# An attention and expert block: up products and logits from the centred x1, the deviation put into the router's weights, weights read from PSUM

## The chip, the cores and the metric

The kernel runs on one Trainium2 chip, on all 8 cores at once. Core c takes batch c/2 and one half of its 256 queries, so each core has 128 query rows and no core waits for another. The metric is the device time of the slowest core in microseconds.

## The reference

With x of shape 4 x 256 x 128, all in fp32:

```
x1 = x + attention(layernorm(x), ctx, ctx, mask)      # 16 heads of 8, output projection with bias
x2 = layernorm(x1)                                    # (x1 - mean) / sqrt(var + 1e-5)
score  = sigmoid(x2 @ gate_w.T)                       # 32 experts
choice = score + gate_bias                            # 4 groups of 8; the 2 groups with the largest top-2 sums stay
top 8 of the choices left; weight = 2.5 * score / (sum of the 8 scores + 1e-20)
y = x1 + sum over the 8 experts of weight * (silu(x2 @ gate.T) * (x2 @ up.T)) @ down.T
       + shared expert (128 hidden units, without a weight)
```

Each expert has 64 hidden units. Since the second layer norm has no scale of its own, x2 of a row is the centred x1 of that row times one number, rstd2.

## The kernel before

Every core computes all experts for its 128 rows. The hidden units of the 32 experts, 2048, lie in 16 weight tiles of 128 columns, and the shared expert is a 17th. A tile of hidden units holds 4 units of each expert, so one 128 x 128 array of weights (unit of the tile by row) serves all 16 tiles. The tiles are worked on in six groups, `FFN_GROUPS`: group 0 is the shared expert (one tile), groups 1 to 3 have four tiles each, groups 4 and 5 two each. A matmul in fp32 shows in the trace as two passes, so a group of four tiles has 8 entries.

The code is written by hand for each engine, and each engine works through its list in order. An engine waits for another through a semaphore with a fixed count; there is no scheduler. On VectorE, `link` makes the next instruction wait for the one before, where it reads its result.

The stretch around the change begins when attention is done. TensorE (lines 436 to 443) adds up the turned, centred x1 in PSUM out of centred inputs (`x1cT`), and then x1 itself (`proj_done`). VectorE copies `x1cT` to SBUF (line 718), then takes the statistics of x1 (lines 720, 721). GpSimd adds epsilon and raises to the power -0.5 (lines 270, 272), which gives `rstd2`, one number for each row. TensorE spreads and transposes it (`turn_deviations`, line 448), and VectorE multiplies it into `x1cT`, which gives `x2T` (line 724). `logits` (line 453) is made of x2T. Meanwhile TensorE makes the up products of groups 1 and 2 (`EARLY`) out of `x1cT`, so without rstd2; the transpose of the deviation is put between their tiles. All other up products and all gate products are made of x2T.

The router follows: ScalarE takes the exponential of the negated logits (line 603), and VectorE does a chain of small operations on 32 columns or fewer (lines 743 to 768), up to `wfin`, the weights spread over the 4 units of each expert. In this chain the shared expert's product is put in (line 736), followed by the group mask `gmask` (line 757) and the masked choices `cmask` (line 758). TensorE transposes `wfin` into PSUM (`spread_weights`, line 494, put between the tiles of up group 4). VectorE multiplies it by the turned rstd2 for the early groups (`early_wb`, line 776); ScalarE copies it to SBUF (`wb`, line 610) for GpSimd.

The hidden values are silu(gate) * up * weight. This work is divided among three engines. Group 1: ScalarE copies the up product to SBUF (line 598), GpSimd multiplies by the gate (line 276), VectorE by the weights (line 729). Group 2: both products on VectorE (lines 736, 729). Groups 3 to 5: GpSimd multiplies gate by weights (line 282), VectorE by the up product in PSUM (line 736). The down products (`down`, line 503) add up all groups in one bank of PSUM, and VectorE adds x1 (line 789). The gate products go round a ring of three PSUM banks (`FFN_RING`); GpSimd can't read PSUM in this kernel, so its operands are copied to SBUF first.

The order of TensorE is: up 1, up 2, logits, gate 0, up 0, gate 1, gate 2, gate 3, up 3, gate 4, up 4, gate 5, down 0, up 5, down 1 to 5.

## Time and profile before

| | |
|---|---|
| time, median of 3 runs | 54.68 us |
| the three runs | 45.4, 54.78, 54.68 us |
| span of the profiled execution, core 6, the slowest | 43.7 us |
| spans of the eight cores | 42.4 to 43.7 us |
| time that fits the profiled execution (span and what lies around it) | 45.4 us |
| TensorE busy | 37.3 us, 85% |
| VectorE busy | 25.2 us, 58% |
| ScalarE busy | 19.2 us, 44% |
| GpSimd busy | 9.9 us, 23% |
| last weights landed (issued at 4.54, 14.0 us to landing) | 18.5 us after the start |

The span counts from the first to the last instruction of a core, the time also what lies around them. No time is given for the profiled execution alone; of the three runs only one is near its span. Busy shares are averages over the whole span. TensorE's matmuls overlap, so that 85% busy does not mean that it has no room. Rows of the timeline are groups of like instructions: the start of the first, the time from there to the end of the last, and how many there are. PEld is TensorE's loading of weights, which runs beside the matmuls.

### The profile page before, as it was taken

Reading aid. Unit: us, or ns where it says so; the run is one execution under the profiler, and the core shown is the slowest. Engines: PE = TensorE matmul, PEld = TensorE weight load, DVE = VectorE, ACT = ScalarE, POOL = GpSimd, SP = SyncE. Lnnn points to the kernel's source line nnn. Section 1 sums busy time; section 2 is a strip of 40 time slices with the busy share of each in tenths; the row PEclk is TensorE's granted clock in tenths of the full one; section 3 lists DMA queues with packets and bytes.
Section 4 is the critical chain, followed back from the end, with each engine's and each line's share of the span. In section 5 each row is a group of like instructions: output and inputs, shape, how many; then the busy total and the mean of one; then the engine's idle time right before and its main releaser. Section 6 shows DMA issues by size and latency. Waiting matters only on the chain.

```text
span 43.7 us, 759 instructions; the slowest of 8 cores (42.4 to 43.7 us)
## 1 busy us (share of the span) xinstructions
PE 37.3 (85%) x265; PEld 27.3 (62%) x265; DVE 25.2 (58%) x70; ACT 19.2 (44%) x61; POOL 9.9 (23%) x19
## 2 busy tenths in 40 slices
PE   3997418999999999999999997999999679779900
PEld 1421205985546775556677676989999479579700
DVE  0000546644786999559559224224899899995020
ACT  0940031545561998699922420268995007000000
POOL 5600095040000500000002300510046006993000
PEclk9999998556999999999999999999999999999999
DMA  0049798999999996000000000000000000000002
GB/s 0 2 169 382 114 169 233 396 350 335 342 334 342 366 342 215 16 0 15 0 0 0 7 0 0 0 0 0 7 0 15 0 0 0 0 0 0 0 0 60
DMA packets 1588, 4.61 MB, mean 105 GB/s; under 512 B 176, under 2 KB 944, under 8 KB 1200
## 3 DMA queue, kind: packets, MB, share of 16 engines
q1 hardware_dynamic: 1440, 4.29, 32.4%
q10 hardware_dynamic: 144, 0.26, 1.6%
q8 instruction: 2, 0.03, 0.3%
q14 instruction: 2, 0.02, 0.1%
HBM read 4.49 MB, written 0.07 MB: 104 GB/s over the span
## 4 chain that ended last, share of the span: by engine, by line
PE 59%; DVE 21%; DMA 9%; issue 4%; POOL 1%; ACT 0%; DVEq 0%; POOLq 0%
PE t_ps L317 10%; DMA x_sb<-in_x 9%; PE o_ps L345 9%; PE s_ps L295 8%; PE o_ps L503 7%; PE s_ps L289 5%; PE t_ps L486 5%; DVE hid L729 4%; DVE gmask L757 2%; PE m_ps L360 2%; PE o_ps L380 2%; PE t_ps L357 2%; PE t_ps L360 2%; PE o_ps L357 1%; POOL rstd L252 1%
## 5 line engine op out<-in xcount | busy, mean ns | idle before, releaser
L554 ACT ACTIVATE prob<-s_ps,minus_top 128x256 f32<-128x256 f32 x16 | 7.4, 484 | 0.5 <-DVE minus_top L649 0.5
L654 DVE TENSOR_REDUCE minus_top<-s_ps 128x2 f32<-128x512 f32 x7 | 4.8, 688 | 1.2 <-PE s_ps L295 1.2
L317 PE MATMUL t_ps<-q_in,prob 128*128 128x128 f32 x30 | 5.0, 287 | 0.0
L503 PE MATMUL o_ps<-wd_sb,hid 128*128 128x128 f32 x34 | 4.5, 281 | 0.5 <-DVE hid L729 0.5
L462 PE MATMUL s_ps<-x2T,wg_sb 128*128 128x128 f32 x34 | 4.5, 277 | 0.0
L503 PEld LDWEIGHTS o_ps<-wd_sb,hid 128*128 128x128 f32 x34 | 4.0, 191 | 0.8 <-DVE hid L729 0.7
L295 PE MATMUL s_ps<-k_stack,q_stack 24*128 24x256 f32 x16 | 4.3, 340 | 0.0
L662 DVE COPY probT<-t_ps 128x512 f32<-128x512 f32 x5 | 3.4, 687 | 1.4 <-PE t_ps L317 1.4
L345 PE MATMUL o_ps<-probT,v_wide 128*32 128x128 f32 x64 | 4.2, 278 | 0.0
L295 PEld LDWEIGHTS s_ps<-k_stack,q_stack 24*128 24x128 f32 x16 | 2.5, 188 | 2.7 <-issue 2.6
L462 PEld LDWEIGHTS s_ps<-x2T,wg_sb 128*128 128x128 f32 x34 | 4.1, 192 | 0.0
L354 PE MATMUL o_ps<-const-bfloat16-1.0 128*32 128x512 bf16 x8 | 3.4, 605 | 0.8 <-PEq L838 0.8
L317 PEld LDWEIGHTS t_ps<-q_in,prob 128*128 128x128 f32 x30 | 3.1, 141 | 1.4 <-issue 0.8
L282 POOL TENSOR_TENSOR gw_sb<-gate,wb 128x256 f32<-128x256 f32 (+1 forms) x3 | 3.3, 1120 | 2.9 <-ACT wb L610 2.9
L554 ACT ACTIVATION_READ_ACCUMULATOR prob<-s_ps,minus_top 128x1 f32 x16 | 3.4, 216 | 0.0
L289 PE MATMUL s_ps<-bias,identb 128*128 128x512 bf16 (+1 forms) x9 | 3.4, 374 | 0.0
L345 PEld LDWEIGHTS o_ps<-probT,v_wide 128*32 128x32 f32 x64 | 2.6, 109 | 1.0 <-issue 0.7
L624 DVE BATCH_NORM_STATS2 stats<-x_sb 128x6 f32<-128x128 f32 x1 | 0.3, 295 | 4.6 <-DMA x_sb<-in_x 4.6
L606 ACT ACTIVATE gate<-s_ps 128x512 f32<-128x512 f32 (+2 forms) x6 | 2.6, 472 | 0.3 <-PE s_ps L462 0.3
L532 ACT ACTIVATE k_high<-s_ps 128x256 fp32r<-128x256 f32 x2 | 0.8, 384 | 4.5 <-PE s_ps L357 4.5
L266 POOL TENSOR_SCALAR wo_centred<-v_in,wo_mean_var 128x128 f32<-128x128 f32 x1 | 0.6, 604 | 8.8 <-DVE wo_mean_var L682 8.8
L354 PEld LDWEIGHTS o_ps<-const-bfloat16-1.0 128*32 128x32 bf16 x8 | 1.0, 138 | 2.4 <-issue 2.4
(121 smaller groups left out, 60.2 us busy)
## 6 DMA issues: line engine op xcount, KB each, us to landing
wg_sb<-in_wgT SPq DMA_DIRECT2D x1, 1088.0 KB, 8.3
wu_sb<-in_wuT SPq DMA_DIRECT2D x1, 1088.0 KB, 11.0
wd_sb<-in_wdT SPq DMA_DIRECT2D x1, 1088.0 KB, 14.0
k_in<-in_kpack ACTq DMA_DIRECT2D x1, 256.0 KB, 4.2
r_in<-in_rpack SPq DMA_DIRECT2D x1, 256.0 KB, 5.9
q_in<-in_qpack SPq DMA_DIRECT2D x1, 193.0 KB, 3.9
v_in<-in_vpack SPq DMA_DIRECT2D x1, 144.0 KB, 5.8
mask_sb<-in_mask SPq DMA_DIRECT2D x1, 128.0 KB, 3.6
```

The lines of the kernel that those rows point to most:

```text
L282: nc.gpsimd.tensor_tensor(gw_sb[:, k, 0:count * P].rearrange("f (i t) -> f i t", t=P), gate[:, k, 0:count * P].rearrange("f (i t) -> f i t ...
L289: nc.tensor.matmul(place, identb[:, :], bias[:, :].unsqueeze(1).broadcast_to([P, heads, S]), start=True, stop=False, skip_group_check=True)
L295: return nc.tensor.matmul(s_place(u, i), q_stack[rows_of, t, :], k_stack[rows_of, t, :], start=False, stop=True, skip_group_check=True)
L317: last = nc.tensor.transpose(t_place(u, i)[:, c, :], prob[:, u % P_RING, i, c * P:(c + 1) * P], ident)
L345: last = nc.tensor.matmul(o_ps[ROWS * r:ROWS * (r + 1), 0:P], v_wide[:, c, slot, r, :], probT[:, u % P_RING, c, i * P:(i + 1) * P], start= ...
L354: nc.tensor.matmul(bank[0:ROWS, :], ones[:, 0:ROWS], ones, start=True, stop=True, skip_group_check=True)
L462: last = nc.tensor.matmul(g_bank(k)[:, i * P:(i + 1) * P], wg_sb[:, (first + i) * P:(first + i + 1) * P], x2T[:, :], start=True, stop=True)
L503: last = nc.tensor.matmul(o_ps[:, 0:D], hid[:, k, i * P:(i + 1) * P], wd_sb[:, first + i, :], start=(k == 0), stop=(k == NFG - 1 and i == ...
L554: nc.scalar.activation(prob[:, u % P_RING, i, :], s_place(u, i), ACT.Exp, bias=minus_top[:, h:h + 1], accum_out=z[:, h:h + 1]).then_inc(p_ ...
L606: nc.scalar.activation(gate[:, k, 0:count * P], g_bank(k)[:, 0:count * P], ACT.Silu).then_inc(gate_ready, 1)
L654: nc.vector.tensor_reduce(minus_top[:, UH * u:UH * (u + 1)], s_bank(u).rearrange("q (i k) -> q i k", k=S), AX.X, ALU.max, negate=True).the ...
L662: nc.vector.tensor_copy(probT[:, u % P_RING, :, :].rearrange("k c q -> k (c q)"), t_bank(u)).then_inc(pT_dve, 1)
```

## The change

- The up products of all routed groups (1 to 5) and the logits are made of `x1cT`, the centred x1, so none of them waits for the deviation. Only the shared expert's up product and the gate products take x2T.
- The missing factor is put in where each row's number is at hand: the logits' exponential gets `scale=minus_rstd2`, a column of -rstd2, and `wfin` is multiplied by `scaled_rstd2`, 2.5 * rstd2. The early weights and the turned rstd2 in SBUF fall away.
- The projection is now made ahead of the turned copy. `x1cT` is copied by ScalarE, and epsilon is added on VectorE; GpSimd keeps the power.
- PSUM is laid out anew: five routed up products fill the four banks of `s_ps`, the gate products go round two banks of `t_ps`, and each up product stays until it is used.
- TensorE's order becomes: logits, up 1, transposed deviation, up 2 to 5, gate 0, up 0, gate 1, gate 2, transposed weights, gate 3, 4, 5, down 0 to 5.
- VectorE multiplies by the gate and then by the weights for every routed group, reading the weights straight from PSUM (`wb_place`); only the first product of group 3 is GpSimd's. All of this stands behind `wfin` in its list.
- Group mask and masked choice become one operation. The table for Silu is asked for by a dummy operation right behind the exponential.

```diff
@@ -197,14 +199,20 @@
+        x1cT_place, logit_place = t_ps[:, 0, 0:P], t_ps[:, 1, 0:E]
+        rstd2T_place, wb_place = o_ps[:, 0:P], m_ps[:, 0:P]
...
+        UP_ORDER = (1, 2, 3, 4, 5, 0)
+
+        def g_place(k):
+            return t_ps[:, k % GATE_RING, 0:FFN_GROUPS[k][1] * P]
+
+        def u_place(k):
+            if k == 0:
+                return o_ps[:, 2 * P:3 * P]
+            first, count = FFN_GROUPS[k]
+            return s_ps[:, first // 4, first % 4 * P:(first % 4 + count) * P]
...
@@ -267,21 +275,11 @@
             pool.wait_ge(var_ready, 2)
-            nc.gpsimd.tensor_scalar(vareps2[:, :], mean_var2[:, 1:2], EPS, None, ALU.add).then_inc(vareps2_ready, 1)
-            pool.wait_ge(vareps2_ready, 1)
             nc.gpsimd.tensor_tensor(rstd2[:, :], vareps2[:, :], minus_half[:, :], ALU.pow).then_inc(rstd_ready, 1)
             pool.wait_ge(up_copied, 1)
...
+            pool.wait_ge(gate_ready, POOL_GROUP + 1)
+            nc.gpsimd.tensor_tensor(gw_sb[:, POOL_GROUP, :], gate[:, POOL_GROUP, :], up_sb[:, :], ALU.mult).then_inc(pool_gu_ready, 1)
@@ -436,62 +434,45 @@
             pe.wait_ge(xb_centred_ready, 1)
-            nc.tensor.matmul(s_ps[:, 3, 0:P], xb_centred[:, :], ident, start=True, stop=False)
+            nc.tensor.matmul(x1cT_place, xb_centred[:, :], ident, start=True, stop=False)
             pe.wait_ge(oT_ready, 1)
+            nc.tensor.matmul(m_ps[:, 0:D], oT[:, :], wo, start=False, stop=True).then_inc(proj_done, 1)
             pe.wait_ge(wo_centred_ready, 1)
-            nc.tensor.matmul(s_ps[:, 3, 0:P], wo_centred[:, :], oT[:, :], start=False, stop=True).then_inc(x1cT_ps, 1)
-            nc.tensor.matmul(m_ps[:, 0:D], oT[:, :], wo, start=False, stop=True).then_inc(proj_done, 1)
+            nc.tensor.matmul(x1cT_place, wo_centred[:, :], oT[:, :], start=False, stop=True).then_inc(x1cT_ps, 1)
...
             def logits():
-                pe.wait_ge(x2T_ready, 1)
...
+                nc.tensor.matmul(logit_place, x1cT[:, :], gw, start=True, stop=True).then_inc(logit_ready, 1)
...
+                if k == 1:
+                    pe.wait_ge(eneg_ready, 1)
+                if k >= GATE_RING:
+                    pe.wait_ge(gate_ready, k - GATE_RING + 1)
...
-                    last = nc.tensor.matmul(u_bank(k)[:, i * P:(i + 1) * P],
+                    last = nc.tensor.matmul(u_place(k)[:, i * P:(i + 1) * P],
                                             wu_sb[:, (first + i) * P:(first + i + 1) * P],
-                                            (x1cT if k in EARLY else x2T)[:, :], start=True, stop=True)
+                                            (x1cT if k else x2T)[:, :], start=True, stop=True)
...
             def spread_weights():

                 pe.wait_ge(wfin_ready, 1)
-                nc.tensor.transpose(m_ps[:, 0:P], wfin[:, :, :].rearrange("t e i -> t (e i)"),
+                pe.wait_ge(x1_ready, 1)
+                nc.tensor.transpose(wb_place, wfin[:, :, :].rearrange("t e i -> t (e i)"),
                                     ident).then_inc(wb_ps, 1)
@@ -505,20 +486,23 @@
-            for k in EARLY:
+            pe.wait_ge(x1cT_ready, 1)
+            logits()
+            pe.wait_ge(d_wu, 16)
+            up_product(1)
+            turn_deviations()
+            for k in range(2, NFG):
                 up_product(k)
-            logits()
+            pe.wait_ge(d_wg, 16)
+            pe.wait_ge(x2T_ready, 1)
             gate_product(0)
             up_product(0)
-            for k in range(1, 4):
+            gate_product(1)
+            gate_product(2)
+            spread_weights()
+            for k in range(3, NFG):
                 gate_product(k)
-            up_product(3)
-            gate_product(4)
-            up_product(4)
-            gate_product(5)
-            down(0)
-            up_product(5)
-            for k in range(1, NFG):
+            for k in range(NFG):
                 down(k)
@@ -591,23 +575,22 @@
-            act.wait_ge(var_ready, 2)
+            act.wait_ge(x1cT_ps, 1)
+            nc.scalar.activation(x1cT[:, :], x1cT_place, ACT.Copy).then_inc(x1cT_ready, 1)
+
+            act.wait_ge(stats2_ready, 1)
             nc.scalar.activation(x1[:, :], m_ps[:, 0:D], ACT.Copy).then_inc(x1_ready, 1)

-            act.wait_ge(u_ready, 1)
-            nc.scalar.activation(up_sb[:, :], u_bank(EARLY[0]), ACT.Copy).then_inc(up_copied, 1)
-
-            act.wait_ge(x2T_ready, 1)
-            nc.scalar.activation(rstd2T[:, :], o_ps[:, 0:P], ACT.Copy).then_inc(rstd2T_ready, 1)
             act.wait_ge(logit_ready, 1)
-            nc.scalar.activation(eneg[:, :], m_ps[:, 0:E], ACT.Exp, scale=-1.0).then_inc(eneg_ready, 1)
+            act.wait_ge(minus_rstd2_ready, 1)
+            nc.scalar.activation(eneg[:, :], logit_place, ACT.Exp, scale=minus_rstd2[:, :]).then_inc(eneg_ready, 1)
+            nc.scalar.activation(tiny[:, :], ones[:, 0:1], ACT.Silu)
+
+            act.wait_ge(u_ready, UP_ORDER.index(POOL_GROUP) + 1)
+            nc.scalar.activation(up_sb[:, :], u_place(POOL_GROUP), ACT.Copy).then_inc(up_copied, 1)
             for k, (_, count) in enumerate(FFN_GROUPS):
                 act.wait_ge(g_ready, k + 1)
-                nc.scalar.activation(gate[:, k, 0:count * P], g_bank(k)[:, 0:count * P], ACT.Silu).then_inc(gate_ready, 1)
-                if k == 3:
-
-                    act.wait_ge(early_wb_ready, 1)
-                    nc.scalar.activation(wb[:, :], m_ps[:, 0:P], ACT.Copy).then_inc(wb_ready, 1)
+                nc.scalar.activation(gate[:, k, 0:count * P], g_place(k), ACT.Silu).then_inc(gate_ready, 1)
@@ -714,29 +697,34 @@
-            dve.wait_ge(x1cT_ps, 1)
-            nc.vector.tensor_copy(x1cT[:, :], s_ps[:, 3, 0:P]).then_inc(x1cT_ready, 1)
             dve.wait_ge(proj_done, 1)
-            link(nc.vector.bn_stats(stats2[:, :], m_ps[:, 0:D]))
-            nc.vector.bn_aggr(mean_var2[:, :], stats2[:, :]).then_inc(var_ready, 1)
+            nc.vector.bn_stats(stats2[:, :], m_ps[:, 0:D]).then_inc(stats2_ready, 1)
+            dve.wait_ge(stats2_ready, 1)
+            link(nc.vector.bn_aggr(mean_var2[:, :], stats2[:, :]))
+            nc.vector.tensor_scalar(vareps2[:, :], mean_var2[:, 1:2], EPS, None, ALU.add).then_inc(var_ready, 1)
+            dve.wait_ge(rstd_ready, 2)
+            nc.vector.tensor_scalar(minus_rstd2[:, :], rstd2[:, :], -1.0, None, ALU.mult).then_inc(minus_rstd2_ready, 1)
+            scaled = nc.vector.tensor_scalar(scaled_rstd2[:, :], rstd2[:, :], ROUTED_SCALING, None, ALU.mult)
             dve.wait_ge(x1cT_ready, 1)
             dve.wait_ge(rstd2T_ps, 1)
-            nc.vector.tensor_tensor(x2T[:, :], x1cT[:, :], o_ps[:, 0:P], ALU.mult).then_inc(x2T_ready, 1)
-
...
+            def by_weights(k):

                 count = FFN_GROUPS[k][1]
+                nc.vector.tensor_tensor(hid[:, k, 0:count * P].rearrange("f (i t) -> f i t", t=P),
+                                        gw_sb[:, k, 0:count * P].rearrange("f (i t) -> f i t", t=P),
+                                        wb_place.unsqueeze(1).broadcast_to([P, count, P]), ALU.mult).then_inc(hid_ready, 1)
+
+            def by_up(dst, k, done):
                 count = FFN_GROUPS[k][1]
                 dve.wait_ge(u_ready, UP_ORDER.index(k) + 1)
+                dve.wait_ge(gate_ready, k + 1)
+                nc.vector.tensor_tensor(dst[:, k, 0:count * P], u_place(k), gate[:, k, 0:count * P],
                                         ALU.mult).then_inc(done, 1)
...
+            link(scaled)
             dve.wait_ge(eneg_ready, 1)
-            dve.wait_ge(gate_ready, 1)
-            by_up(hid, gate[:, 0, :], 0, hid_ready)
-            link(nc.vector.tensor_scalar(gmask[:, :], gleft[:, 0:NG], TAKEN, None, ALU.is_equal))
-            link(nc.vector.tensor_tensor(cmask[:, :].rearrange("p (g e) -> p g e", e=GE),
-                                         choice[:, :].rearrange("p (g e) -> p g e", e=GE),
-                                         gmask[:, :].unsqueeze(2).broadcast_to([P, NG, GE]), ALU.mult))
+            link(nc.vector.scalar_tensor_tensor(out=cmask[:, :].rearrange("p (g e) -> p g e", e=GE),
+                                                in0=gleft[:, 0:NG].unsqueeze(2).broadcast_to([P, NG, GE]), scalar=TAKEN,
+                                                in1=choice[:, :].rearrange("p (g e) -> p g e", e=GE),
+                                                op0=ALU.is_equal, op1=ALU.mult))

@@ -765,24 +751,22 @@
-            nc.vector.tensor_scalar(wfin[:, :, :], wsel[:, :].unsqueeze(2).broadcast_to([P, E, IT]), ROUTED_SCALING,
-                                    winv[:, :], ALU.mult, ALU.mult).then_inc(wfin_ready, 1)
-
-            dve.wait_ge(gate_ready, EARLY[1] + 1)
-            by_up(gw_sb, gate[:, EARLY[1], :], EARLY[1], gu_ready)
-
+            nc.vector.tensor_scalar(wfin[:, :, :], wsel[:, :].unsqueeze(2).broadcast_to([P, E, IT]), winv[:, :],
+                                    scaled_rstd2[:, :], ALU.mult, ALU.mult).then_inc(wfin_ready, 1)
+
+            by_up(hid, 0, hid_ready)
+            by_up(gw_sb, 1, gu_ready)
+            by_up(gw_sb, 2, gu_ready)
             dve.wait_ge(wb_ps, 1)
-            dve.wait_ge(rstd2T_ready, 1)
-            nc.vector.tensor_tensor(early_wb[:, :], m_ps[:, 0:P], rstd2T[:, :], ALU.mult).then_inc(early_wb_ready, 1)
-            dve.wait_ge(early_wb_ready, 1)
+            dve.wait_ge(gu_ready, 2)
+            by_weights(1)
+            by_weights(2)
             dve.wait_ge(pool_gu_ready, 1)
-            by_weights(hid, gw_sb, early_wb, EARLY[0], hid_ready)
-            dve.wait_ge(gu_ready, 1)
-            by_weights(hid, gw_sb, early_wb, EARLY[1], hid_ready)
-
-            for k in range(3, NFG):
-                dve.wait_ge(gw_ready, k - 2)
-                by_up(hid, gw_sb[:, k, :], k, hid_ready)
+            by_weights(3)
+            for k in range(4, NFG):
+                by_up(gw_sb, k, gu_ready)
+                dve.wait_ge(gu_ready, k - 1)
+                by_weights(k)
```

## Rows read from the trace of the kernel before

**Rows 1.** The page: its first line, and granted TensorE clock in 40 slices of the span.
```profile
span 43.7 us, 759 instructions; the slowest of 8 cores (42.4 to 43.7 us)
...
PEclk9999998556999999999999999999999999999999
```

**Rows 2.** Chain of waits from 29.84 us on: start us, us, what.
```profile
29.84 0.21 ACT eneg L603
...
30.07 0.19 DVE eneg L743
...
32.19 0.29 DVE hid L736
32.48 1.09 DVE gmask L757
...
33.59 0.20 DVE cmask L758
...
36.68 1.77 DVE hid L729
...
38.50 2.96 PE o_ps L503 x24
...
41.48 0.29 DVE y_sb L789
```

**Rows 3.** Timeline, two stretches: start us, us, engine, line, operation, tiles, count, [idle before].
```profile
5.14 0.15 DVE L626 TENSOR_SCALAR vareps<-mean_var 128x1 f32<-128x1 f32 x1
...
6.03 0.53 DVE L628 TENSOR_SCALAR xn<-x_sb,mean_var,rstd 128x128 f32<-128x128 f32 x1 [0.74 <-POOL rstd L252]
...
26.85 0.29 DVE L718 COPY x1cT<-s_ps 128x128 f32<-128x128 f32 x1 [0.58 <-PE s_ps L442]
27.08 0.30 DVE L720 BATCH_NORM_STATS2 stats<-m_ps 128x6 f32<-128x128 f32 x1
27.26 1.19 PEld L486 LDWEIGHTS t_ps<-x1cT,wu_sb 128*128 128x128 f32 x10 [0.41 <-issue]
...
27.41 0.18 DVE L721 BATCH_NORM_AGGREGATE mean_var<-stats 128x2 f32<-128x6 f32 x1
27.63 0.28 ACT L595 ACTIVATE x<-m_ps 128x128 f32<-128x128 f32 x1 [2.21 <-DVE mean_var L721]
27.68 0.23 POOL L270 TENSOR_SCALAR vareps<-mean_var 128x1 f32<-128x1 f32 x1 [3.30 <-DVE mean_var L721]
28.00 0.57 POOL L272 TENSOR_TENSOR rstd<-vareps,minus_half 128x1 f32<-128x1 f32 x1
...
28.62 0.32 PE L448 MATMUL o_ps<-q_in,rstd 128*128 128x128 f32 x1
...
29.05 0.29 DVE L724 TENSOR_TENSOR x2T<-x1cT,o_ps 128x128 f32<-128x128 f32 x1 [1.46 <-PE o_ps L448]
...
30.06 2.76 PEld L462 LDWEIGHTS s_ps<-x2T,wg_sb 128*128 128x128 f32 x24
...
32.26 1.27 POOL L276 TENSOR_TENSOR gw_sb<-gate,up_sb 128x512 f32<-128x512 f32 x1 [3.69 <-ACT gate L606]
...
34.96 0.28 DVE L768 TENSOR_SCALAR wfin<-wsel,winv 128x128 f32<-128x128 f32 x1
```

**Rows 4.** Groups of instructions kept apart by form: busy us and mean ns of one.
```profile
L554 ACT ACTIVATE prob<-s_ps,minus_top 128x256 f32<-128x256 f32 x16 | 7.4, 484 | 0.5 <-DVE minus_top L649 0.5
...
L606 ACT ACTIVATE gate<-s_ps 128x512 f32<-128x512 f32 x3 | 1.8, 595 | 0.3 <-PE s_ps L462 0.3
...
L282 POOL TENSOR_TENSOR gw_sb<-gate,wb 128x512 f32<-128x512 f32 x1 | 1.5, 1464 | 2.9 <-ACT wb L610 2.9
...
L736 DVE TENSOR_TENSOR hid<-t_ps,gw_sb 128x256 f32<-128x256 f32 x2 | 0.8, 425 | 0.3 <-POOL gw_sb L282 0.3
L736 DVE TENSOR_TENSOR gw_sb<-t_ps,gate 128x512 f32<-128x512 f32 x1 | 0.7, 683 | 0.0
```

**Rows 5.** Line 729 by itself: duration ns as minimum/median/maximum, first and last start.
```profile
L729 DVE TENSOR_TENSOR hid<-gw_sb,early_wb x2: 692/1226/1759, 36.1 to 36.7; 128x512 f32<-128x512 f32 x2
```

More of the change, by code:

```diff
@@ L44 @@
 NFG = len(FFN_GROUPS)
-EARLY = (1, 2)
-FFN_RING = 3
+GATE_RING = 2
+POOL_GROUP = 3
 MASKED = -float(2**100)
@@ L122, in build @@
         x1, x1cT = sb("x1", [P, D]), sb("x1cT", [P, P])
-        rstd2T, x2T = sb("rstd2T", [P, P]), sb("x2T", [P, P])
+        x2T = sb("x2T", [P, P])
+        minus_rstd2, scaled_rstd2 = sb("minus_rstd2", [P, 1]), sb("scaled_rstd2", [P, 1])
         stats2, mean_var2, rstd2 = sb("stats2", [P, 6]), sb("mean_var2", [P, 2]), sb("rstd2", [P, 1])
@@ L128, in build @@
         gbest, gtake, gleft = sb("gbest", [P, 8]), sb("gtake", [P, 8]), sb("gleft", [P, 10])
-        gmask, cmask = sb("gmask", [P, NG]), sb("cmask", [P, E])
+        cmask = sb("cmask", [P, E])
         ebest, eleft = sb("ebest", [P, 8]), sb("eleft", [P, E])
         wsel, wsum, winv, wfin = sb("wsel", [P, E]), sb("wsum", [P, 1]), sb("winv", [P, 1]), sb("wfin", [P, E, IT])
-        wb, early_wb = sb("wb", [P, P]), sb("early_wb", [P, P])
         gate = sb("gate", [P, NFG, 4 * P])
@@ L150, in build @@
         dve_step = sem("dve_step")
-        var_ready, vareps2_ready, rstd_ready = sem("var_ready"), sem("vareps2_ready"), sem("rstd_ready")
+        stats2_ready = sem("stats2_ready")
+        var_ready, rstd_ready = sem("var_ready"), sem("rstd_ready")
         xn_ready, xnT_ps, xnT_ready = sem("xn_ready"), sem("xnT_ps"), sem("xnT_ready")
@@ L438, in _ @@
             pe.wait_ge(xb_centred_ready, 1)
-            nc.tensor.matmul(s_ps[:, 3, 0:P], xb_centred[:, :], ident, start=True, stop=False)
+            nc.tensor.matmul(x1cT_place, xb_centred[:, :], ident, start=True, stop=False)
             pe.wait_ge(oT_ready, 1)
+            nc.tensor.matmul(m_ps[:, 0:D], oT[:, :], wo, start=False, stop=True).then_inc(proj_done, 1)
             pe.wait_ge(wo_centred_ready, 1)
-            nc.tensor.matmul(s_ps[:, 3, 0:P], wo_centred[:, :], oT[:, :], start=False, stop=True).then_inc(x1cT_ps, 1)
-            nc.tensor.matmul(m_ps[:, 0:D], oT[:, :], wo, start=False, stop=True).then_inc(proj_done, 1)
+            nc.tensor.matmul(x1cT_place, wo_centred[:, :], oT[:, :], start=False, stop=True).then_inc(x1cT_ps, 1)
             def turn_deviations():
                 pe.wait_ge(rstd_ready, 2)
-                nc.tensor.transpose(o_ps[:, 0:P], rstd2[:, :].broadcast_to([P, P]), ident).then_inc(rstd2T_ps, 1)
+                nc.tensor.transpose(rstd2T_place, rstd2[:, :].broadcast_to([P, P]), ident).then_inc(rstd2T_ps, 1)
             def logits():
-                pe.wait_ge(x2T_ready, 1)
-                pe.wait_ge(x1_ready, 1)
-                nc.tensor.matmul(m_ps[:, 0:E], x2T[:, :], gw, start=True, stop=True).then_inc(logit_ready, 1)
+                nc.tensor.matmul(logit_place, x1cT[:, :], gw, start=True, stop=True).then_inc(logit_ready, 1)
             def gate_product(k):
                 first, count = FFN_GROUPS[k]
-                if k == 0:
-                    pe.wait_ge(d_wg, 16)
-                if k >= FFN_RING:
-                    pe.wait_ge(gate_ready, k - FFN_RING + 1)
+                if k == 1:
+                    pe.wait_ge(eneg_ready, 1)
+                if k >= GATE_RING:
+                    pe.wait_ge(gate_ready, k - GATE_RING + 1)
                 for i in range(count):
-                    last = nc.tensor.matmul(g_bank(k)[:, i * P:(i + 1) * P],
+                    last = nc.tensor.matmul(g_place(k)[:, i * P:(i + 1) * P],
                                             wg_sb[:, (first + i) * P:(first + i + 1) * P], x2T[:, :],
@@ L723, in _ @@
             dve.wait_ge(rstd2T_ps, 1)
-            nc.vector.tensor_tensor(x2T[:, :], x1cT[:, :], o_ps[:, 0:P], ALU.mult).then_inc(x2T_ready, 1)
-            def by_weights(dst, src, weights, k, done):
+            nc.vector.tensor_tensor(x2T[:, :], x1cT[:, :], rstd2T_place, ALU.mult).then_inc(x2T_ready, 1)
+            def by_weights(k):
                 count = FFN_GROUPS[k][1]
-                nc.vector.tensor_tensor(dst[:, k, 0:count * P].rearrange("f (i t) -> f i t", t=P),
-                                        src[:, k, 0:count * P].rearrange("f (i t) -> f i t", t=P),
-                                        weights[:, :].unsqueeze(1).broadcast_to([P, count, P]), ALU.mult).then_inc(done, 1)
```

36 lines of the change are left out of this document (4 added, 32 removed).

## The prediction

> **What bounds the kernel now.** I read the spans of the cores first, then the page, then the chain of waits from the projection on, and last the timeline of that stretch. All eight cores do the same work on other queries; the page is that of core 6, whose span is 43.7 us. It shows the TensorE clock granted in part between about 7 and 11 us and in full afterwards [rows 1], so the stretch around the change can be read undisturbed. Until the attention output is projected, TensorE holds the chain, and nothing there is edited. From there the chain runs: deviation on GpSimd, transposed, x2T, logits, exponential, then a VectorE chain of small router steps from 30.07 to the end of wfin at 35.24, then VectorE products, and from 38.50 on 24 down passes of TensorE, with the last addition at 41.48 [rows 2]. Two places in it are remarkable. The group mask, an operation on 4 columns, lies in the chain with 1.09 us, while its engine's other operations of that size take 0.15 [rows 2, 3]. And the second routed product takes 1.76 us where the same form took 0.69 just before it [rows 5]. Both ran beside a big product of GpSimd, the mask beside one of 1.27 us that began at 32.26 [rows 3]: VectorE and GpSimd hindered each other where VectorE took all its tensors from SBUF.
>
> TensorE's own need is small against the stretch. 24 passes start in 2.76 us, so a pass costs (2.76 - 0.19)/23 = 0.112 us and a weight tile, of two passes, 0.223 [rows 3]. The 17 weight tiles need 34 passes each for gate, up and down, logits 2 and the two transposes one each, together 106 passes or 11.8 us; the stage takes from 27.26 to 41.46, 14.2 us [rows 2, 3]. The prize is that 2.4 us.
>
> **The change, part by part**, on the clock of core 6.
>
> Deviation. The projection now comes before the turned copy of x1, so it is ready two passes earlier and the statistics begin at 26.85, when VectorE today begins the copy, instead of 27.08. The aggregate ends 0.51 later, at 27.36; the addition of epsilon costs 0.15 on VectorE in place of 0.23 and a second start on GpSimd; with 0.09 from VectorE to GpSimd the power runs 27.63 to 28.20 instead of 28.00 to 28.57 [rows 3]. That 0.37 us is not cashed: x1cT is now copied by ScalarE (0.28 us, as its other 128x128 copy) from 27.08 to 27.36, not by VectorE until 27.14, so TensorE takes up its work at 27.48 instead of 27.26, and the deviation's transpose stands behind 10 passes (2 logits, 8 up): 27.48 + 1.12 = 28.60, against 28.62 today [rows 3]. x2T stays at 29.05 to 29.34. This edit is worth nothing; its cover is TensorE's queue.
>
> Logits and exponential. Two passes at 27.48 give logits by about 27.9. The exponential waits for the negated deviation (0.15 us behind 28.20, done 28.4) and takes 0.21 today [rows 2]; with a scale read from a column it may take more, but hardly as much as the exponentials of attention, which read their bias from a column, have 256 columns and take 0.48 [rows 4]. It ends by 28.9. But the router's chain stands behind x2T in VectorE's queue, so it starts at 29.37, against 30.07: **0.70 us** saved, bounded by x2T and not by logits. The load of the Silu table, 1.28 us at 30.05 today, now comes right behind it and is over by 30.2, ahead of the first gate product at 31.8: hidden.
>
> Router chain. From 30.07 to the first hidden product at 32.19 it stays as it is, 2.12 us. Then the shared expert's product and the mask, 33.59 - 32.19 = **1.40 us**, leave it [rows 2]; the fused mask and choice costs what cmask cost: bounds 0.15 and 0.20, I take 0.20. The rest, 33.59 to 35.24, is 1.65. GpSimd is idle meanwhile, as its one product left needs gate group 3, which TensorE makes only after wfin. wfin gets two column scalars: 0.28 as now, or up to 0.53 as the normalization early in the trace, which had two [rows 3]. wfin ends at 29.37 + 2.12 + 1.65 = 33.14, 2.1 us earlier.
>
> TensorE. After the transpose (28.71): 24 up passes to 31.40, gate and up of the shared tile to 31.84, gate groups 1 and 2 to 33.63, the weights' transpose (wfin 0.5 earlier, so that even the 0.53 is hidden), its result at 33.96. Gate group 3 starts to 34.64 and ends 34.80, group 4 starts to 35.08. Then a new wait: with two gate banks group 5 needs the Silu of group 3, 0.60 us [rows 4], done at 35.44. TensorE waits 0.4 us there, and the down products are queued behind it: group 5 to 35.93, the first down to 36.15, 32 more passes to 39.73, the last result 39.9.
>
> VectorE. Behind wfin: shared product 0.29, group 1 (its Silu ends 33.6) 33.63 to 34.31, group 2 (Silu ends 34.46) 34.50 to 35.18. Then products with the weights out of PSUM. No row shows this; nearest is a product with one input in PSUM and one in SBUF, 0.68 for 512 columns and 0.42 for 256; below, nothing takes 512 columns faster, above stands the hindered 1.76 [rows 4, 5]. I take 0.68, as the layout is that of the nearest row and only one input uses SBUF. Groups 1 and 2 are done at 35.90 and 36.53. Group 3 waits for GpSimd: 35.44 + 0.1 + 1.27 [rows 3] = 36.83, done 37.55. Groups 4 and 5 take four operations of 0.42 with two handovers of 0.03: 39.2. So VectorE and TensorE arrive together; the last four down passes start at 39.25 and end at 39.9. Removed elsewhere, and all outside the two sums above, are the rescaled weights on VectorE, two copies on ScalarE and three GpSimd products, the largest with 1.46 us [rows 4].
>
> The Trainium skill, VectorE: DVE Perf Modes, section The TRN2 errata, gives a PSUM source 62 cycles at 0.96 GHz more than an SBUF source, 0.065 us. By that the five products would cost 0.32 us more in all and the gain would be an estimated 1.1. The trace speaks against it: 0.68 with PSUM beside 0.69 with SBUF alone [rows 4, 5].
>
> **Sum.** The last addition moves from 41.48 to 39.95, 1.5 us; I keep 0.1 for TensorE restarting behind more waits (a first down pass took 0.38 instead of 0.28), so **1.4 us**. Span 43.7 to 42.3. The three times shown are 45.4, 54.78 and 54.68. Only 45.4, which is 1.7 above the span, is near the profiled execution's own time, and I take it for that; the median 54.68 is 11.0 above the span, and nothing in the trace shows those 9.3 us more. Against its own time the forecast is 44.0. Since two of three executions stand at the upper level, and the time given is a median, I forecast 54.7 - 1.4 = **53.3 us**, and name 44.0 as the place of the same result where executions fall to the lower level.
>
> **Rivals.**
> 1. Handovers and the tail. VectorE now carries all weighting, some 5.4 us behind wfin, with a wait inside each group. If each of the seven handovers cost 0.1 more, or GpSimd's product were drawn out to 1.46 [rows 4], the gain is 0.7 to 0.9: 53.9 (or 44.6), within 2%. For it: VectorE and TensorE arrive within 0.1. Against: the handover behind the mask took 0.02 (33.57 to 33.59) [rows 2].
> 2. In the executions at 54.7 TensorE is granted its lower clock, 1.2 instead of 2.4 GHz, for long stretches. Then every pass is dearer, TensorE reaches the weights' transpose after wfin even today, the 2.1 us saved on the router were hidden anyway, and only the stalls in the tail remain: 0 to 0.6, that is 54.4. For it: 9.3 us is more than a launch's scatter, and the dip of core 6 shows that the clock can fall [rows 1]. Against: both upper times agree within 0.1, and a clock that falls in one stretch would scatter.
> 3. Slower: the weights in PSUM are read dearly. If the five products took 1.76 and, for 256 columns, half of the surplus more, they would add 3 x 1.08 + 2 x 0.5 = 4.2 us, of which 0.3 fall in the wait for GpSimd: 2.5 us slower than before, 57.2 (47.9). It decides from a surplus of 0.35 us for each: (1.4 + 0.3)/5. Against it stands every row with an input in PSUM.
> 4. The change does not do what it says: the chain of the router does not move since x2T is late, say because 34 up passes go ahead. In the order of the queue the transpose comes after 10, so that only the ScalarE copy could be late: the gain falls to 1.1 if it takes 0.3 more; in my range.
>
> **Chances.** Forecast 0.66, rival 1 0.14, rival 2 0.10, rival 3 0.06, rival 4 0.04. About 2%, 1.1 us at the upper level and 0.9 at the lower, is what can be told from no change. Faster by over 2%: 0.66 and a part of rivals 1 and 4, 0.70; slower 0.07; within 0.23. The forecast's own range is 52.6 (all the idle 2.4 us less 0.3) to 53.7 at the upper level. The level itself is uncertain, about one in three for the lower, 43.4 to 44.5, so a range that holds 8 in 10 must reach down to it, and up to the unchanged time: 43.5 to 54.8.
>
> **What would show it.** Right: the router chain starts by 29.4 on core 6's clock, 2.3 us behind the statistics' start as 30.07 is 3.0 behind today; the fused mask takes 0.2; wfin ends before TensorE comes to its transpose; products out of PSUM take 0.68; a wait of 0.4 before gate group 5; GpSimd has one product of 1.27. Wrong: the exponential ending after x2T, a wait at the weights' transpose, products over 0.75, TensorE waiting for hid in groups 3 to 5 by more than 0.3.

## The result, and the profile after

Four executions of the changed kernel took 53.17, 54.04, 54.57 and 53.61 us, median 53.83; the kernel before had 50.04 in the median of four (45.01 to 54.78), a ratio of 1.181 with an interval of 1.151 to 1.211. The ratio rests on 45.4 and 45.01 us of the kernel before and 53.17 and 53.61 us of the changed one, because executions are set aside as slow by the median of a die's four cores, which does not see the one or two cores at a low TensorE clock that each of the latter two had. In the next comparison, with 7 and 11 executions, the medians were 52.66 and 54.17. The cores of the profiled execution tell the rest; columns are span and mean granted clock of each.

```profile
core 0: 40.3 us, clock 1.000
core 1: 41.1 us, clock 1.000
core 2: 51.4 us, clock 0.767
core 3: 40.4 us, clock 1.000
core 4: 41.3 us, clock 1.000
...
```

Seven cores need 40.3 to 41.3 us, where the kernel before needed 42.4 to 43.7 [rows 1]. Core 2 needs 51.4, and the time of the program is its own. The page of core 2 shows where (granted clock in 40 slices of 1.28 us), and the windows of core 2 and of core 4 (stretch and its length, then busy us and instructions of PE, PEld, DVE, ACT and POOL, granted clock, DMA share, GB/s) what TensorE did meanwhile. The clock column is a share of 2.4 GHz, so 0.50 is 1.2 GHz. The first block is core 2, the second core 4.

```profile
PEclk9999975555555555555555559999999999999999
```

```profile
8.00:12.00 4.00, 3.56 (x12) 1.98 (x10) 1.63 (x5) 1.39 (x7) 0.46 (x1) 0.50 0.89 166
12.00:20.00 8.00, 8.00 (x23) 4.49 (x23) 4.33 (x9) 4.42 (x18) 0.61 (x1) 0.50 0.93 341
20.00:30.00 10.00, 10.00 (x45) 6.02 (x46) 4.15 (x6) 4.55 (x19) 0.00 (x0) 0.50 0.01 3
34.00:51.40 17.40, 14.46 (x138) 13.64 (x138) 10.05 (x39) 6.01 (x14) 1.85 (x2) 1.00 0.02 5
```

```profile
8.00:12.00 4.00, 3.68 (x17) 2.19 (x17) 2.66 (x8) 2.31 (x11) 0.45 (x1) 1.00 1.02 336
12.00:16.00 4.00, 4.00 (x24) 2.64 (x23) 3.62 (x9) 3.10 (x14) 0.61 (x1) 1.00 0.98 320
```

From about 7 to 31 us, in projections and attention, core 2 is granted 1.2 GHz: its 12 to 20 us hold 23 matmuls, core 4's half as long a stretch holds 24. None of that code is edited. When the edited stage comes, from 34 us on, the clock is full again. In the trace before, core 6 shows a fall of the same kind [rows 1], but it was over within four slices.

**The edited stage** can therefore be compared in every core. I take core 4 of the changed kernel; the chain of waits from the projection on:

```profile
26.03 0.29 ACT x1cT L579
...
26.36 0.41 PE t_ps L449 x2
26.77 0.97 PE s_ps L466 x8
27.74 0.11 PE o_ps L446
27.85 2.68 PE s_ps L466 x24
...
30.98 1.79 PE t_ps L458 x16
32.77 0.11 PE m_ps L475
32.88 0.91 PE t_ps L458 x8
33.78 0.02 issue
33.80 0.61 ACT gate L593
...
34.46 0.71 PE t_ps L458 x4
35.17 3.81 PE o_ps L484 x34
38.98 0.02 issue
39.00 0.29 DVE y_sb L773
```

The router has left the chain, where it filled most of 29.84 to 36 us before [rows 2]; it is TensorE throughout, but for the copy of x1cT, one Silu and the last addition. The down passes run as a block of 34, where 24 of them stood behind a wait before. Timeline of the same core (start, duration, engine, operation):

```profile
25.81 0.30 DVE L701 BATCH_NORM_STATS2 stats<-m_ps 128x6 f32<-128x128 f32 x1 [0.58 <-PE m_ps L439]
...
26.60 0.57 POOL L278 TENSOR_TENSOR rstd<-vareps,minus_half 128x1 f32<-128x1 f32 x1 [3.27 <-DVE vareps L704]
...
27.45 0.29 ACT L586 ACTIVATE eneg<-t_ps,minus_rstd 128x32 f32<-128x32 f32 x1 [0.98 <-DVE minus_rstd L706]
...
27.96 0.29 DVE L710 TENSOR_TENSOR x2T<-x1cT,o_ps 128x128 f32<-128x128 f32 x1 [0.54 <-PE o_ps L446]
28.17 0.18 DVE L731 TENSOR_SCALAR eneg<-eneg 128x32 f32<-128x32 f32 x1
...
31.65 0.35 DVE L754 TENSOR_SCALAR wfin<-wsel,winv,scaled_rstd 128x128 f32<-128x128 f32 x1
...
34.30 1.28 DVE L715 TENSOR_TENSOR hid<-gw_sb,m_ps 128x512 f32<-128x512 f32 x2
```

From the statistics to the last addition it is 13.19 us here, against 41.48 - 27.08 = 14.40 before [rows 2, 3]. Counted from the product oT, which comes just ahead of the projection, so that the swap of the two products is in it, 14.06 against 15.49: **1.43 us less**. These lengths are the same within 0.02 us in all eight cores of both traces, core 2 included.

### The profile page after: what moved, and what is told of

Its sections match the earlier page's. It is cut to its first block, busy times and chain, and to the rows that moved or that the text cites. A ratio compares the mean times of both kernels' runs of the same rounds, so it can differ in the third digit from the quotient of the medians.

```text
span 51.4 us, 757 instructions; the slowest of 8 cores (40.3 to 51.4 us)
## 1 busy us (share of the span) xinstructions
PE 45.6 (89%) x265; PEld 31.4 (61%) x265; DVE 25.0 (49%) x73; ACT 19.4 (38%) x61; POOL 6.4 (12%) x15
## 4 chain that ended last, share of the span: by engine, by line
PE 75%; DMA 14%; SPq 3%; ACT 2%; issue 1%; DVE 1%
DMA v_in<-in_vpack 14%; PE t_ps L315 13%; PE s_ps L293 12%; PE o_ps L343 10%; PE o_ps L484 7%; PE s_ps L466 7%; PE s_ps L287 7%; PE t_ps L458 7%; PE o_ps L378 2%; PE m_ps L358 2%; PE o_ps L355 2%; ACT gate L593 1%; SPq L241 1%; SPq L239 1%; SPq L240 1%
## 5 line engine op out<-in xcount | busy, mean ns | idle before, releaser
L315 PE MATMUL t_ps<-q_in,prob 128*128 128x128 f32 x30 | 7.3, 386 | 0.0
L293 PEld LDWEIGHTS s_ps<-k_stack,q_stack 24*128 24x128 f32 x16 | 4.0, 304 | 5.0 <-issue 5.0
L293 PE MATMUL s_ps<-k_stack,q_stack 24*128 24x256 f32 x16 | 6.7, 505 | 0.0
L287 PE MATMUL s_ps<-bias,identb 128*128 128x512 bf16 (+1 forms) x9 | 5.2, 581 | 0.0
L458 PE MATMUL t_ps<-x2T,wg_sb 128*128 128x128 f32 x34 | 4.5, 278 | 0.2 <-ACT gate L593 0.2
L458 PEld LDWEIGHTS t_ps<-x2T,wg_sb 128*128 128x128 f32 x34 | 4.1, 192 | 0.4 <-ACT gate L593 0.4
L466 PE MATMUL s_ps<-x1cT,wu_sb 128*128 128x128 f32 x32 | 3.9, 278 | 0.0
L466 PEld LDWEIGHTS s_ps<-x1cT,wu_sb 128*128 128x128 f32 x32 | 3.7, 192 | 0.0
L593 ACT ACTIVATE gate<-t_ps 128x512 f32<-128x512 f32 (+2 forms) x6 | 2.7, 472 | 2.6 <-PE t_ps L458 2.6
L715 DVE TENSOR_TENSOR hid<-gw_sb,m_ps 128x512 f32<-128x512 f32 (+1 forms) x5 | 2.8, 580 | 0.4 <-POOL gw_sb L282 0.3
```

The lines of the kernel that those rows point to most:

```text
L287: nc.tensor.matmul(place, identb[:, :], bias[:, :].unsqueeze(1).broadcast_to([P, heads, S]), start=True, stop=False, skip_group_check=True)
L293: return nc.tensor.matmul(s_place(u, i), q_stack[rows_of, t, :], k_stack[rows_of, t, :], start=False, stop=True, skip_group_check=True)
L315: last = nc.tensor.transpose(t_place(u, i)[:, c, :], prob[:, u % P_RING, i, c * P:(c + 1) * P], ident)
L458: last = nc.tensor.matmul(g_place(k)[:, i * P:(i + 1) * P], wg_sb[:, (first + i) * P:(first + i + 1) * P], x2T[:, :], start=True, stop=True)
L466: last = nc.tensor.matmul(u_place(k)[:, i * P:(i + 1) * P], wu_sb[:, (first + i) * P:(first + i + 1) * P], (x1cT if k else x2T)[:, :], sta ...
L593: nc.scalar.activation(gate[:, k, 0:count * P], g_place(k), ACT.Silu).then_inc(gate_ready, 1)
```

## The experiments

**Is the 53 us an early event, or the change's?** The changed kernel once more, with more executions:

> The changed kernel as it is, beside the kernel before, in more executions. Theory E (an early event): the 53.8 us come from single cores whose TensorE clock falls to 1.2 GHz at about 7 us, ahead of all edited code, and stays there for some 20 us; it hits both kernels, by chance of how the clock stands at the start. Then cores at full clock have spans of 40.2 to 41.5 us here and 42.4 to 43.6 us in the kernel before, in every execution, and the kernel before shows the same low-clock cores with spans of about 53 us in at least a third of its executions. Theory C (the change brings it): the kernel before has such cores in less than a fifth of its executions, this kernel in nearly all. Theory S (the change itself is slower): also its cores at full clock are slower than those of before.

Measured: median 52.66 us over 7 executions (44.2 to 54.27), 54.17 over 11 of the kernel before (45.41 to 55.58). I call a core held up when its span is over 46 us (the others reach 45.8 us at most). Held up were 15 of 56 cores here, 18 of 88 before. The other cores with a full clock have a median span of 41.15 us here and 42.3 before. Where the mean clock is 0.80, the spans are 50.0 to 51.3 here and 51.8 to 52.9 before, with medians of 50.9 and 52.5. So a core at full clock gains 1.2 us and a held-up one 1.6. Over all comparisons 68 of 248 cores of the kernel before were held up, and 42 of 160 of kernels with the changed code and its early part as it was: 27 and 26%. Theory C falls, and Theory S too. The expectation "a third of the executions" was too low: of 31 executions of the kernel before only 3 had no such core, and of 20 of the changed code only 2.

Theory E names a fall from the high clock at about 7 us. The falls that the traces of all runs record begin between 7.0 and 12.2 us, and for a part of the held-up cores there is no such fall. Nine of the 110, with 52.4 to 54.4 us, show a mean granted clock of 0.999 or 1.000. One of them was traced, core 3 of the run a_mask below (52.4 us):

```profile
12.00:20.00 8.00, 8.00 (x23) 4.55 (x22) 4.33 (x9) 4.43 (x18) 0.61 (x1) 1.00 0.89 326
20.00:30.00 10.00, 10.00 (x45) 6.03 (x45) 4.20 (x7) 4.46 (x19) 0.00 (x0) 1.00 0.01 4
```

The clock column says 1.00, but the matmuls, 23 and 45, are as many as in core 2 above at 0.50; core 4 above, at full pace and further on in the code, has 57 and 105 in the same windows. Its first key projection takes 1.22 us for two passes and its second 1.06, where core 4 above took 0.70 and 0.60. This core was slow from its first projection on, so it did not fall at 7 us, and the granted clock as recorded does not show every slow stretch; the count of matmuls does. That too is ahead of all edited code.

**Does TensorE's thin early use bring it?** Added to the changed kernel (a_fill) and to the one before (b_fill), where `fill(n)` issues n idle products of 512 columns on the whole 128 x 128 array into `o_ps`:

```diff
             k_proj(0).then_inc(k_ps, 1)
+            fill(3)
...
             q_proj(1).then_inc(q_ps, 1)
+            fill(2)
```

> The changed kernel with five more idle products of 512 columns on all 128 rows in TensorE's early waits (three behind the first key projection, two behind the second query projection), which write a bank that is overwritten later. Theory E: the clock falls because TensorE is thinly used between 4 and 9 us; with the gaps filled the low-clock cores go away, every core has a granted clock above 0.95, and the time is 42.5 to 43.5 us, in all executions within 2%. Theory C: the fall is brought by the later code, so fillers at 5 to 8 us don't matter: 53 to 54 us again. Theory S: no core at low clock and still over 45.4 us.

> The kernel before with the same five fillers. Theory E: no low-clock core, 44.5 to 45.5 us in all executions, so that the changed kernel with fillers is 1.4 to 2.1 us or 3 to 4.6% faster than this one: the size that the prediction gave for the change. Theory C: 45.0 us too, but the changed kernel with fillers stays at 53 to 54. Theory S: this one is faster than the changed kernel with fillers.

Measured: 47.76 us (44.27 to 53.12), 3 of 6 executions without a held-up core, 4 of 48 cores held up; and 52.79 us (45.2 to 54.72), 3 of 7, 6 of 56 cores. The expectation of none was a miss, but 10 of 104 is far from the 33 of 144 of both kernels in that comparison. In the clean executions 44.3 stand against 45.2 to 45.4. The warm-up products alone, made 128 columns wide:

> The changed kernel, no added products, but its eight warm-up products use all 128 columns of the array instead of 32. Theory E in the form that the early waits count: no difference to the changed kernel, low-clock cores in half or more of the executions and 53 to 54.5 us. In the form that the strength of the warm-up counts: fewer low-clock cores and a median near 43.5 us. Theories C and S: 53 to 54.5 us as well.

52.95 us, 11 of 56 cores held up. Beside 15 of 56 without the edit, the strength of the warm-up does nothing that can be told.

Then five more fillers in the first part of attention, where TensorE works on scores with 24 rows of the array (one more each stands behind `scores(2)` and `scores(3)`):

```diff
+            fill(2, t_ps[:, 0, :])
             first_scores()
             scores(1)
+            fill(1, t_ps[:, 0, :])
```

> The changed kernel with the five fillers of before and five more behind them, in the first part of attention (two ahead of the first scores, one each behind the scores of units 1, 2 and 3, into a bank that is free by then). The falls of the clock seen so far begin either near 7 to 8 us or near 12 us; the earlier five fillers thinned them from 38 of 176 cores to 10 of 104. Theory E: with the stretch from 8 to 12 us filled too they nearly all go, fewer than 1 core in 30 has a granted clock under 0.9, most executions have none, and the time is 44.2 + 5 x 0.216 = 45.3 us at most, 44.5 if a part of the fillers lies in waits. A rival, that the fall follows from something other than how TensorE is used (what the other cores of the die draw): as many as with five fillers or more, and a median over 50 us.

> The kernel before with the same ten fillers. Theory E: nearly no low-clock cores, 45.4 + up to 1.1 = 46.5 us at most, and 1.2 to 1.5 us behind the changed kernel with ten fillers: a ratio of 0.967 to 0.975. If the change had no gain of its own: a ratio of 0.99 to 1.01. The rival that the use of TensorE doesn't matter: over 50 us again.

```profile
core 0: 41.8 us, clock 1.000
core 1: 42.9 us, clock 1.000
core 2: 42.6 us, clock 1.000
core 3: 42.4 us, clock 1.000
core 4: 43.3 us, clock 1.000
...
```

(Spans of a_fill2.) Measured: **44.97 us** (44.74 to 45.29), no core of 40 held up; with the kernel before 46.51 us (45.82 to 55.39), 2 cores of 40, both in one execution; the kernel before without fillers stood at 54.31 beside them. 44.97/46.51 = 0.967, at the forecast edge of 0.967 to 0.975. Only the later five fillers:

> The changed kernel with only the later five fillers, from the first scores on. Theory E has two kinds of falls: after the thin use between 4 and 7 us, which begin at 7 to 8 us, and after that of 8.5 to 12 us, which begin near 12. With the later five alone the falls near 12 go and those near 7 stay: low-clock cores in about 5 to 12% of the cores, a median between 44.7 (half the executions clean) and 53, and falls in the trace, if any, begin before 9 us. If the later stretch alone counts: none, and 44.7 us. If only the number of fillers counts: as with the early five, some 10%, and falls also near 12.

48.76 us (44.65 to 50.63), 4 of 48 cores held up, and those by less: mean clocks of 0.86 to 0.93 and spans of 46.6 to 48.8 instead of 0.80 and 51. The trace of one execution shows one recorded fall, in core 2 from 8.5 us, over by 12 us, and the slowest core, core 4 (44.8 us), ran at half pace to about 13 us under a recorded clock of 1.00: 17 matmuls from 12 to 16 us, where core 5 had 24. Each group of five alone leaves 4 of 48 cores held up, so the early five do not make it rarer than the later five do. What differs is the length: 46.6 to 48.8 us with the later five against 48.7 to 51.3 with the early five (a_fill). That the later five end a slow stretch sooner fits these few cores, no more. That no fall should begin near 12 us fits the one recorded fall, which is little.

**Was it GpSimd that held up the mask, and what was that worth?** The kernel before, with one wait more in GpSimd's list:

```diff
             pool.wait_ge(gate_ready, EARLY[0] + 1)
+            pool.wait_ge(wfin_ready, 1)
             nc.gpsimd.tensor_tensor(gw_sb[:, EARLY[0], :], ...
```

> The kernel before, where only GpSimd's product of group 1 waits for the router's last weights (one added wait), so that it no longer runs beside the group mask. Theory P (the mask was held up by GpSimd's product through SBUF): the mask takes 0.15 us instead of 1.16, the weights are ready 1.0 us sooner behind the start of the router chain (4.2 instead of 5.2 us), and since TensorE waited 0.9 us for them, the stretch from the statistics to the last addition shrinks by 0.5 to 0.9 us of the 14.4, less what GpSimd's later product now holds up. Rival Q (the mask is slow by itself, for its comparison or its 4 columns): it still takes 1.1 us and nothing moves.

Timeline of its core 2:

```profile
31.74 0.16 DVE L758 TENSOR_SCALAR gmask<-gleft 128x4 f32<-128x4 f32 x1
...
33.75 1.27 POOL L277 TENSOR_TENSOR gw_sb<-gate,up_sb 128x512 f32<-128x512 f32 x1 [5.83 <-DVE wfin L769]
...
34.98 3.53 POOL L283 TENSOR_TENSOR gw_sb<-gate,wb 128x512 f32<-128x512 f32 x3
35.13 2.80 DVE L730 TENSOR_TENSOR hid<-gw_sb,early_wb 128x512 f32<-128x512 f32 x2 [0.74 <-POOL gw_sb L277]
36.84 0.97 PEld L504 LDWEIGHTS o_ps<-wd_sb,hid 128*128 128x128 f32 x8 [1.66 <-DVE hid L730]
```

The mask fell from 1.16 to 0.16 and the router chain from 5.17 to 4.17 us, so Theory P holds for the mask. But the stage did not shrink: 14.54 us, 0.14 more. GpSimd's product moved into the tail, where VectorE's two products with the weights now took 2.80 us instead of 2.37, and TensorE waited 1.5 us for them. The edit took a microsecond off the router and gave it back in the tail, so it does not tell what the microsecond alone is worth; it tells that moving GpSimd's product out of the router's way is no gain here, where VectorE's products with the weights read SBUF beside it. Its two executions took 45.0 and 55.9 us, the second with two cores held up.

**Is reading the weights from PSUM dear, or is it the gain?** The changed kernel with the weights copied to SBUF:

```diff
+                if k == 2:
+                    act.wait_ge(wb_ps, 1)
+                    nc.scalar.activation(wb[:, :], wb_place, ACT.Copy).then_inc(wb_ready, 1)
...
-                                        wb_place.unsqueeze(1).broadcast_to([P, count, P]), ALU.mult)...
+                                        wb[:, :].unsqueeze(1).broadcast_to([P, count, P]), ALU.mult)...
```

> The changed kernel, but ScalarE copies the router's transposed weights to SBUF (behind the Silu of gate group 2), and VectorE's five products with the weights read them there. If reading weights from PSUM costs nothing and spares the meeting with GpSimd: of the five products the one or two that run beside GpSimd's product of group 3 take 1.2 to 1.8 us instead of 0.69 (or GpSimd's takes longer), Silu of group 3 comes 0.3 us later at most, and the stretch from the statistics to the last addition grows from 13.19 to 13.4 to 14.2 us. By the cost of a PSUM source that the page on VectorE states, 0.065 us for each product, it would shrink by up to 0.3 us where VectorE sets the end, and the products of 512 columns take 0.62 us.

Its core 1, chain and timeline:

```profile
33.66 2.38 DVE hid L719 x2
36.04 0.04 issue
36.08 2.96 PE o_ps L485 x24
```

```profile
33.91 1.57 POOL L283 TENSOR_TENSOR gw_sb<-gate,up_sb 128x512 f32<-128x512 f32 x1 [7.38 <-ACT gate L594]
```

The stage took 13.90 us, 0.71 more. The first two products with the weights end 2.38 us after their start, where they took 1.28 out of PSUM, GpSimd's product takes 1.57 instead of 1.27, and TensorE's 24 down passes stand behind them again, as before the change. The first of VectorE's products, begun before GpSimd's, took 0.69, the second 1.76; the copy itself held nothing up, as the Silu of group 3 begins 8.87 us after oT in both kernels. So half of the change's 1.43 us hangs on one operand's place. All four executions (51.63 to 54.74 us) had cores held up, so the times themselves do not tell it.

**Which engine sets the end of the changed kernel?** Two edits of it: mask and choice as two operations, and the first down product ahead of gate group 5.

> The changed kernel with group mask and masked choice as two operations again. As GpSimd has nothing to do beside them: the mask takes 0.16 us, the chain from its start to the weights takes 4.0 us instead of 3.83, and as TensorE comes to the weights' transpose 0.5 us after they are ready, the stretch from the statistics to the last addition stays at 13.19 us. If the mask were slow by itself: 1.1 us more in the chain and 0.5 us more in the stretch. If VectorE's tail set the end: 0.2 us more.

> The changed kernel with the first down product (two passes, 0.22 us) ahead of gate group 5 instead of behind it, so that it fills a part of the wait for the second gate bank. In the trace of the changed kernel TensorE then has 34 down passes in a row, so it is the engine that sets the end: 0.2 us less from the statistics to the last addition (13.0 instead of 13.2). If VectorE's tail set the end instead, nothing moves.

With two operations the mask takes 0.17 and the chain 4.03 us instead of 3.83, and the stage stays at 13.19: the router is covered. With the moved down product the stage takes 13.11, 0.08 less, not 0.2. The chain of its core 4:

```profile
34.17 0.71 PE t_ps L458 x4
34.88 3.73 PE o_ps L484 x32
```

At the pace of the changed kernel (3.81 us for 34) the 32 passes would take 3.59, so TensorE stands idle for 0.14 us in them. It does so at their head: the first pass of group 1 begins 10.10 us after oT, right behind VectorE's first product with the weights, which ends at 10.05, and the second pass follows 0.21 later instead of 0.11. In the last groups it loses less than 0.01 us. In the changed kernel VectorE's last product ends at 13.18 and TensorE's passes on it begin at 13.42, 0.24 us behind, in a_down 0.15. The executions took 53.78 to 54.55 us (a_down, 8 of 24 cores held up) and 54.17 and 43.74 us (a_mask).

**The version that beats both**: ten fillers and the moved down product.

> The changed kernel with all ten fillers and the first down product ahead of gate group 5. Both parts have been seen alone: ten fillers gave 44.97 us in the median with no core at low clock in 40, the down product 0.08 us less from the statistics to the last addition (13.11 for 13.19). Theory E: 44.9 us, every execution between 44.5 and 45.4, and a ratio to the kernel before of 0.82 to 0.84 by medians. If the ten fillers' clean executions were luck (at one low-clock core in 5, forty clean ones have a chance under 0.001; at one in 20, of 0.13): some executions over 50 us.

45.26 us in the median of 6 (43.97 to 53.78), against 54.76 of the kernel before in 11. Three executions lie between 45.19 and 45.56, two at 43.97 and 44.49, and one had a core at clock 0.80, so the expectation that every execution lies under 45.4 missed. So a held-up core is made rare, not impossible: with ten fillers 1 of 88 cores of the changed kernel. Against the version without the moved product (44.97) nothing can be told.

## Why the prediction was right and wrong

The working of the edited stage held, step by step, counted from oT:

| step | forecast | measured |
|---|---|---|
| power done earlier, behind the swapped projection | 0.37 | 0.36 |
| x2T begins after oT | 3.07, as before | 3.02 |
| router chain begins earlier | 0.70 | 0.86 |
| router chain, start to end of the weights | 3.77 | 3.83 |
| exponential with a column for its scale | 0.21 to 0.48 | 0.29 |
| TensorE's wait ahead of gate group 5 | 0.4 | 0.24 in the matmuls, 0.43 in the loads |
| weights out of PSUM, 512 and 256 columns | 0.68, 0.42 | 0.69, 0.42 |
| GpSimd's one product | 1.27 | 1.27 |
| last addition earlier | 1.4 | 1.43 |

The router began 0.16 earlier than forecast: x2T began 0.05 sooner, and VectorE's list goes on 0.08 before x2T is written out (28.17 against 27.96 + 0.29), where the forecast had it 0.03 behind. The chain grew by 0.06 since `wfin` with its two column scalars took 0.35, between the forecast's 0.28 and 0.53. The scale column was hidden as said. Reading the weights from PSUM cost nothing: 0.69 us, where in a_wb the same form with both inputs in SBUF took 0.68 once GpSimd was idle, and 0.42 against 0.42 to 0.43 for 256 columns. The Trainium skill, VectorE: DVE Perf Modes, section The TRN2 errata, has a PSUM source dearer by 62 cycles, an estimated 0.065 us for each product; these measurements do not bear that out. That VectorE and TensorE would end within 0.1 of each other was too close: it was 0.24.

The forecast of 53.3 us and the range 43.5 to 54.8 hold the measured 53.83. What went wrong is the direction: 7% were given to a result slower than before, and the comparison says 18% slower. The step that failed is in the first part and in the sum: the low clock in the page was read only for whether the edited stage is undisturbed, which it is, and the gap of 9.3 us between the times was carried along as two "levels" of which "nothing in the trace shows" anything. The rows did show a trace of it: the dip of core 6 [rows 1] is such a fall, cut short. Had I asked what it costs when it lasts, one core of eight at 1.2 GHz through attention, the 9.3 us would have had a candidate, and with it that each execution draws its level anew. The size fits: cores at a mean clock of 0.80 are 10.2 us longer than those at full clock, 52.5 against 42.3. Then four executions of one kernel against four of another can differ by 18% whatever the edit does. The chances took the level as common to both kernels and let only mechanisms of the edit make it slower. In that sense it was chance which executions came, and more of them turned the comparison: 0.972 by the medians of 7 and 11. That 53.83 lies near the forecast of 53.3 is in part luck too: it needed all four executions to have a held-up core, where the prediction gave one in three to the lower level, and 2 of 20 is what the changed code showed.

Rival 2 named the low clock and placed it wrongly. It supposed TensorE slow in the edited stage, so that the router's time was hidden anyway and 0 to 0.6 us stayed. But on held-up cores TensorE is at full pace again by then (the stage takes 13.19 to 13.20 us in all eight cores of a_mask too), and they gain as much as the others. Rival 4 did not come: x2T is no later than before. Rival 3 is refuted by the products at 0.69, and a_wb shows the opposite of it. Rival 1 has something: VectorE runs only a little ahead of TensorE, so that a_down met it at group 1, but no handover grew.

What stays open: why one core is slow and not its neighbour in the same execution. The granted clock changes in the cores at different moments of their own work, and the DMA packets come differently in each; no run here separates the two. That the ten idle products between 5 and 14 us make it rare is shown, 1 of 88 cores against 42 of 160, and 2 of 40 against 68 of 248 in the kernel before. That they do it by filling the array is argued: they also put off all that follows by about 1 us, and no run tries such a delay without the products.

## What to carry to other kernels

Look at each core's span and granted clock, and at how many matmuls it does in a fixed window, before judging an edit of one or two microseconds, and ask of a short dip in one core what it costs where it lasts; then compare the edited stage by itself, between two fixed instructions, in all cores. An operand that VectorE can take from PSUM need not be copied to SBUF, and where GpSimd is at work beside it, leaving it in PSUM saves more than the copy: 0.71 us here, where the copy took 0.27 on ScalarE and held nothing up. A stall taken off a chain can come back further on, as b_pool shows, if what caused it is only moved.

## What the runs showed of the hardware

- A core's granted clock can fall to 1.2 GHz at 7 to 12 us and stay there, from a few to 24 us, while matmuls follow each other without a gap (a score product of 24 rows and 256 columns then takes 0.51 us instead of 0.33); or a core is slow from its first projection on, with a recorded clock of 1.00 (a_mask, core 3). In this kernel about one core in four is held up, 110 of 408, and its span is 4 to 12 us longer.
- Ten idle products of 512 columns on the whole array, some 2 us of work, made it 1 in 88, and added 0.8 us (44.97 against 44.2 in the one clean execution of seven).
- Two VectorE products with both inputs in SBUF and GpSimd's product beside them took 2.38 and 1.57 us, and 1.28 and 1.27 with one of VectorE's inputs in PSUM. A VectorE operation on 4 columns that read SBUF waited out GpSimd's whole product: 1.16 us instead of 0.16.
